# Criss-cross attention on one core: row tiles among the value products, column tiles of neighbouring columns

**Profile.** One profiled execution on the slowest core, in us unless ns is written; L12 is line 12 of the kernel. 1 busy time (PEld: TensorE's weight loads), 2 busy tenths in 40 slices (PEclk: granted clock), 3 DMA queues, 4 the chain that ended last, 5 costly groups with the idle time before them and its releaser, 6 DMA issues.

```text
span 3427.8 us, 68434 instructions
## 1 busy us (share of the span) xinstructions
PE 3074.1 (90%) x24064; PEld 2653.3 (77%) x24064; DVE 2292.3 (67%) x2809; ACT 1955.8 (57%) x3347; POOL 1410.9 (41%) x871
## 2 busy tenths in 40 slices
PE   5989989899898998989889898898989989899896
PEld 5787877878777787887878777787777877778776
DVE  6567675776757767577565775757667576575755
ACT  4646556465564655656556555565645656466563
POOL 4334344343444433443344533445334453344432
PEclk9999999999999999999999999999999999999998
DMA  5383563836539265492644927448274483735736
GB/s 151 79 271 109 173 208 85 292 88 182 192 91 308 70 196 178 94 316 64 210 161 91 317 65 227 147 108 295 66 242 133 123 276 71 260 114 140 254 77 219
DMA packets 526677, 577.79 MB, mean 169 GB/s; under 512 B 49632, under 2 KB 443360, under 8 KB 526304
## 3 DMA queue, kind: packets, MB, share of 16 engines
q1 hardware_dynamic: 505824, 539.41, 51.0%
q10 hardware_dynamic: 20480, 33.57, 3.8%
HBM read 270.80 MB, written 268.44 MB: 157 GB/s over the span
## 4 chain that ended last, share of the span: by engine, by line
PE 64%; issue 9%; DMA 8%; DVE 7%; ACT 5%; POOL 4%; ACTq 2%; SPq 1%; DVEq 0%; POOLq 0%
PE ps L416 15%; PE ps L417 14%; PE ps L418 14%; DMA v_ring<-v_dram 6%; PE ps L470 6%; PE ps L471 6%; PE ps L520 4%; PE ps L522 3%; PE ps L521 3%; POOL split_lo L314 2%; DVE xs L773 2%; ACTq L549 2%; ACT split_hi L542 2%; DVE split_lo L314 1%; DVE more_lo L314 1%
## 5 line engine op out<-in xcount | busy, mean ns | idle before, releaser
L314 POOL TENSOR_TENSOR split_lo<-xs,split_hi 128x1024 fp32r<-128x1024 f32 x288 | 753.0, 2615 | 1343.4 <-ACT split_hi L542 1335.2
L416 PE MATMUL ps<-wv_hi,split_hi 128*128 128x512 f32 x2048 | 819.6, 400 | 11.6 <-POOL split_lo L314 11.6
L723 DVE SCALAR_TENSOR_TENSOR v_rows<-ps,v_mul,v_rows 128x512 f16<-128x512 f32 x512 | 375.1, 748 | 675.9 <-ACT v_rows L601 672.0
L417 PE MATMUL ps<-wv_lo,split_hi 128*128 128x512 f32 x2048 | 814.4, 398 | 0.0
L418 PE MATMUL ps<-wv_hi,split_lo 128*128 128x512 f32 x2048 | 806.3, 394 | 0.0
L601 ACT ACTIVATE v_rows<-ps,v_mul 128x512 f16<-128x512 f32 x512 | 346.4, 683 | 412.1 <-PE ps L418 410.9
L542 ACT ACTIVATE split_hi<-xs 128x1024 fp32r<-128x1024 f32 x368 | 386.3, 1054 | 337.2 <-PE ps L418 250.5
L520 PE MATMUL ps<-pt,v_ring 128*128 128x128 f16 x2048 | 377.7, 228 | 123.8 <-DMA v_ring<-v_dram 110.2
L783 DVE SCALAR_TENSOR_TENSOR xs<-ps,out_mul,xs 128x512 f32<-128x512 f32 x512 | 365.8, 779 | 177.8 <-PE ps L522 176.9
L416 PEld LDWEIGHTS ps<-wv_hi,split_hi 128*128 128x128 f32 x2048 | 387.2, 189 | 112.0 <-DVE v_rows L723 18.5
L418 PEld LDWEIGHTS ps<-wv_hi,split_lo 128*128 128x128 f32 x2048 | 384.5, 188 | 98.0
(11 more groups left out here) (94 smaller groups left out, 6234.5 us busy)
## 6 DMA issues: line engine op xcount, KB each, us to landing
xs<-x_dram SPq DMA_DIRECT2D x256, 512.0 KB, 8.8
v_dram<-v_rows SPq DMA_DIRECT2D x2048, 64.0 KB, 2.1
v_ring<-v_dram SPq DMA_DIRECT2D x256, 512.0 KB, 5.6
out_dram<-xs SPq DMA_DIRECT2D x256, 512.0 KB, 7.1
k_high<-k_high ACTq DMA_DIRECT2D x128, 128.0 KB, 2.5
k_low<-k_low ACTq DMA_DIRECT2D x128, 128.0 KB, 2.8
wv_t_sb<-wv_t_dram SPq DMA_DIRECT2D x1, 1024.0 KB, 7.2
wv_sb<-wv_dram SPq DMA_DIRECT2D x1, 1024.0 KB, 10.7
```

The lines of the kernel that those rows point to most:

```text
L314: eng.tensor_tensor(by_row(slot("lo", s)), x_tiles(m, rows_of(s)), by_row(slot("hi", s)).bitcast(F32), ALU.subtract).then_inc(lo_split_poo ...
L416: pe.matmul(dst, lh, rh, start=(c == 0), stop=False)
L417: pe.matmul(dst, lh, rl, start=False, stop=False)
L723: dve.scalar_tensor_tensor(out=v_tile(m, t)[:, :, P:2 * P], in0=v_bank(t), scalar=v_mul[:, 0:1], in1=v_tile(m, t)[:, :, 0:P], op0=ALU.mult ...
```

**Old kernel.**

| What | Value |
|---|---|
| time, median of 3 runs | 3431.18 us |
| the profiled execution: its time / its span | 3429.63 us / 3427.8 us |
| busy share of the span: PE, DVE, ACT, POOL | 90%, 67%, 57%, 41% |
| TensorE's mean granted clock | 0.975 |
| PE busy / DVE busy / DMA share, 1060 to 1065 us (column tiles) | 1.66 us / 0.00 us / 0.84, clock 0.51 |
| the same, 1110 to 1115 us (QK stage) | 3.82 us / 4.79 us / 1.03 |
| the same, 1145 to 1150 us (scores) | 5.00 us / 0.00 us / 0.01 |
| the same, 1225 to 1230 us (value products) | 5.00 us / 1.14 us / 0.42 |
| the same, 1245 to 1250 us (row tiles) | 4.75 us / 5.00 us / 0.44 |

**Task.**

```python
q = einsum('bchw,oc->bohw', x, Wq) + bq      # 64 channels
k = einsum('bchw,oc->bohw', x, Wk) + bk      # 64 channels
v = einsum('bchw,oc->bohw', x, Wv) + bv      # 512 channels
e_h = einsum('bchw,bcgw->bhwg', q, k)        # keys of the same column
e_h = where(eye(64)[:, None, :], -1e30, e_h) # a pixel is not its own column key
e_w = einsum('bchw,bchu->bhwu', q, k)        # keys of the same row
att = softmax(concatenate([e_h, e_w], axis=3), axis=3)
out_h = einsum('bcgw,bhwg->bchw', v, att[..., :64])
out_w = einsum('bchu,bhwu->bchw', v, att[..., 64:])
out = gamma[0] * (out_h + out_w) + x
```

**Change tried.** Row tiles are applied within the value loop: from value tile 20 on, two row tiles follow each value tile (24 in all), and their additions follow on VectorE. The probabilities of the row sets are transposed behind value tiles 17, 19, 23 and 27. Loads of five of the eight parts of the next x are issued among the stores of the values; two more come behind the first four column loads. Value tiles have three PSUM banks in place of four, row tiles four, column tiles three pairs. A column tile now holds columns 2t, 2t+1 of four neighbouring columns per pair of tiles, where it held columns t, t+1 of both halves of the width. So `col_keys` reads keys in runs of four, the two additions of a column pair become one of 1024 elements, and queries are written with even and odd columns apart. The maximum of |x| (`largest`) is taken for three parts among the additions of the image before, for three in the QK stage and for two behind it, where it was one in the QK stage and seven behind it.

```diff
-    EXP_AT = 5
+    EXP_AT = 4
+    LOAD_AT_TILE = {22: 0, 24: 1, 26: 2, 28: 3, 30: 4}
-    BEHIND_V = [("col", 0), ("x", 0), ("col", 1), ("x", 1), ("col", 2), ("x", 2), ("col", 3), ("x", 3), ("x", 4)] + \
-        [("col", n) for n in range(RING, HALF // 2)] + [("x", 5), ("x", 6)]
+    BEHIND_V = [("col", n) for n in range(RING)] + [("x", 5), ("x", 6)] + \
+        [("col", n) for n in range(RING, HALF // 2)]
-    SETS_AT = (24, 28)
+    SET_BEHIND = {17: 0, 19: 1, 23: 2, 27: 3}
+    ROWS_FROM = 20
+    ROWS_BESIDE = 2 * (HALF - ROWS_FROM)
+    ROW_BANKS = 4
-    EARLY_AMAX = 1
+    LARGEST_AT_COLUMN = {8: 0, 16: 1, 24: 2}
+    LARGEST_IN_QK = {1: 3, 3: 4, 5: 5}
+    LARGEST_LATE = (6, 7)
-        V_BANKS = 4
-        OUT_BANKS = (0, 1, 2, 3, 6, 7)
+        V_BANKS = 3
+        COL_BANKS = (0, 2, 6)
...
         def col_keys(t, part):
-            return ap(part[:, t:t + 1], [(HALF, 2), (1, 2), (W, H)])
+            return ap(part[:, 2 * t:2 * t + 1], [(W, H), (1, 4)])
...
@@ sync, image
                     for a in range(2):
                         for side in range(2):
-                            first = 64 * a + HALF * side
+                            first = 64 * a + side
                             sp.dma_start(v_dram[side, 2 * t + a, 0:HALF, :].rearrange("w (c s) -> w c s", c=CH),
-                                         v_tile(m, t)[first:first + HALF]).then_inc(v_stored, 16)
-                sp.wait_ge(v_stored, b * (HALF * 64) + HALF * 64)
-                sp.wait_ge(pt_lo, b * len(APPLY) + 2)
+                                         v_tile(m, t)[first:first + W - side:2]).then_inc(v_stored[t // ROWS], 16)
+                    if following and t in LOAD_AT_TILE:
+                        next_unit(b, m, LOAD_AT_TILE[t])
+                for part in v_stored:
+                    sp.wait_ge(part, b * (ROWS * 64) + ROWS * 64)
+                sp.wait_ge(pt_lo, b * len(APPLY) + SETS)
...
@@ tensor, image
-                v_tiles(b, EARLY, SETS_AT[0])
-                pe.wait_ge(probs, b * 2 + 1)
-                transposes(0)
-                v_tiles(b, *SETS_AT)
-                transposes(1)
-                v_tiles(b, SETS_AT[1], HALF)
-                pe.wait_ge(probs, b * 2 + 2)
-                for g, (kind, n) in enumerate(APPLY):
-                    if 2 <= g + 1 < len(APPLY):
-                        transposes(g + 1)
...
+                for t in range(EARLY, HALF):
+                    v_tiles(b, t, t + 1)
+                    if t in SET_BEHIND:
+                        transposes(SET_BEHIND[t])
+                    if t >= ROWS_FROM:
+                        apply(2 * (t - ROWS_FROM))
+                        apply(2 * (t - ROWS_FROM) + 1)
+                transposes(SETS)
+                for i in range(ROWS_BESIDE, TILES):
+                    if i >= COL_FROM and i % SET == 0 and i // SET + 1 < len(APPLY):
+                        transposes(i // SET + 1)
+                    apply(i)
...
@@ scalar, column scores to SBUF
-                    tile_step, half_step = (P, 64) if n < GROUPS else (64, P)
+                    tile_step, half_step, step = (P, 64, 1) if n < GROUPS else (2, 1, 4)
...
@@ vector, image
-                    for lo, dst, high in ((0, q_parts[64:128], q_parts[0:64]),
-                                          (64, k_low[m][64:128], k_high[m][64:128])):
-                        last = dve.scalar_tensor_tensor(
...
+                    for e in range(2):
+                        dve.scalar_tensor_tensor(
+                            out=by_parity(q_parts[64:128], i)[:, :, e, :],
...
+                    if i in LARGEST_IN_QK:
+                        largest(b, m, LARGEST_IN_QK[i])
+                for i in LARGEST_LATE:
+                    largest(b, m, i)
...
+                        if t >= ROWS_FROM:
+                            add_row(2 * (t - ROWS_FROM))
+                            add_row(2 * (t - ROWS_FROM) + 1)
...
-                    for a in range(2):
-                        place = ap(xs[m][:, 0, 0, HALF * a + t:HALF * a + t + 1], [(W, CH * H), (1, 2)])
-                        sums = ap(ps[:, OUT_BANKS[i % OUTS], 256 * a:256 * a + 1], [(1, 256), (512, 2)])
-                        dve.scalar_tensor_tensor(out=place, in0=sums, scalar=out_mul[:, 0:1], in1=place,
-                                                 op0=ALU.mult, op1=ALU.add).then_inc(added, 1)
+                    place = ap(xs[m][:, 0, 0, 2 * t:2 * t + 1], [(W, CH * H), (1, 4)])
+                    sums = ap(ps[:, out_bank(i), 0:1], [(1, 256), (256, 4)])
+                    dve.scalar_tensor_tensor(out=place, in0=sums, scalar=out_mul[:, 0:1], in1=place,
+                                             op0=ALU.mult, op1=ALU.add).then_inc(added, 2)
+                    if following and t in LARGEST_AT_COLUMN:
+                        largest(b + 1, 1 - m, LARGEST_AT_COLUMN[t])
```

More of the change, by code:

```diff
@@ L208, in criss_cross @@
         v_lo = sem("v_lo")
-        v_stored = sem("v_stored")
+        v_stored = [sem(f"v_stored{i}") for i in range(UNITS)]
         col_loaded = [sem(f"col_loaded{i}") for i in range(RING)]
@@ L266, in over_line, with out_bank @@
             return stats[:].unsqueeze(2).to_broadcast([P, HALF, 64])
+        def out_bank(i):
+            return i % ROW_BANKS if i < COL_FROM else COL_BANKS[(i - COL_FROM) // 2 % 3] + i % 2
         def v_bank(t):
@@ L272, in pt_bank @@
         def pt_bank(g):
-            return S_BANK + g if g < 2 else PT_BANK + g % 2
+            return 7 if g < SETS else 4 + g % 2
         def transposed(g, a, k):
-            pairs = ps[64 * k:64 * k + 64, pt_bank(g), :].rearrange("p (i n) -> p i n", n=P)
-            return pairs[:, :, 64 * a:64 * a + 64]
+            pairs = ps[64 * k:64 * k + 64, pt_bank(g), 64 * a:64 * a + 1]
+            return ap(pairs, [(P, SET // 2), (1, HALF), (HALF, 2)] if g < SETS else [(P, SET // 2), (2, HALF), (1, 2)])
         def placed(g, part, a, k):
             pairs = pt[64 * a:64 * a + 64, g % 2, part].rearrange("p (i k) n -> p i k n", k=2)
-            return pairs[:, :, k, 64 * a:64 * a + 64]
+            return pairs[:, :, k, 64 * a:64 * a + 64].rearrange("p i (j e) -> p i j e", e=2)
         def whole(g):
-            return pt_first[:, g] if g < 2 else pt_whole[:, g % 2]
+            return (pt_first if g < SETS else pt_whole)[:, g % 2]
         def placed_whole(g, a, k):
-            return whole(g)[64 * a:64 * a + 64].rearrange("p (i k) n -> p i k n", k=2)[:, :, k]
+            return whole(g)[64 * a:64 * a + 64].rearrange("p (i k) (j e) -> p i k j e", k=2, e=2)[:, :, k]
         def by_pool(s):
@@ L360, in next_unit @@
                 sp.wait_ge(out_mm, b * TILES + ROWS * (i + 1))
+                sp.wait_ge(v_stored[i], b * (ROWS * 64) + ROWS * 64)
                 load(b + 1, 1 - m, i)
@@ L432, in v_tiles @@
                         pe.wait_ge(v_lo, b * HALF + t - V_BANKS + 1)
-                    elif t >= V_BANKS - 2:
-                        pe.wait_ge(qk_lo, b * UNITS + UNITS - (V_BANKS - 1 - t))
+                    elif t >= EARLY:
+                        pe.wait_ge(qk_lo, b * UNITS + UNITS - 1)
                     last = products(ps[:, V_BANK + t % V_BANKS, :],
@@ L476, in transposes @@
                     src = s_row if kind == "row" else s_col
-                    if g in (2, 3):
-                        pe.wait_ge(v_lo, b * HALF + HALF - V_BANKS + g % 2 + 1)
+                    pe.wait_ge(probs, b * 2 + (1 if kind == "row" else 2))
+                    if 1 <= g < SETS:
+                        pe.wait_ge(pt_out, b * len(APPLY) + g)
+                    elif g in (SETS, SETS + 1):
+                        pe.wait_ge(v_lo, b * HALF + HALF - 1 + g % 2)
                     for k in range(SET // 2):
@@ L483, in transposes, with apply @@
                     last.then_inc(pt_mm, 1)
-                v_tiles(b, EARLY, SETS_AT[0])
-                pe.wait_ge(probs, b * 2 + 1)
-                transposes(0)
-                v_tiles(b, *SETS_AT)
-                transposes(1)
-                v_tiles(b, SETS_AT[1], HALF)
-                pe.wait_ge(probs, b * 2 + 2)
-                for g, (kind, n) in enumerate(APPLY):
-                    if 2 <= g + 1 < len(APPLY):
-                        transposes(g + 1)
[L495 to L505, removed]
+                def apply(i):
+                    g, k = divmod(i, SET)
+                    kind, n = APPLY[g]
+                    t = SET * n + k
+                    if k == 0:
+                        pe.wait_ge(pt_hi, b * len(APPLY) + g + 1)
+                        pe.wait_ge(pt_lo, b * len(APPLY) + g + 1)
+                    if kind == "row":
+                        pe.wait_ge(v_lo, b * HALF + t + 1)
+                        if t >= ROW_BANKS:
+                            pe.wait_ge(added, b * TILES + t - ROW_BANKS + 1)
+                        v = v_tile(m, t)
+                    else:
+                        turn, place = divmod(t // 2, RING)
```

(108 more changed lines are left out.)

7 lines of the change are left out of this document (4 added, 3 removed).

**Predicted.** TensorE was taken to bound value products and scores, VectorE row tiles and nearly QK, loads the column tiles. Scores -10.5, tail with moved rows -5, QK +3.5 gave -12 us per image, x 16 = -192: 3238 us; predicted 3235 (3140 to 3345).

**Effect.** Change in run time: +3.3%.

The changed kernel takes 3547.51 us (median of 4 runs, 3544.63 to 3554.19); the kernel before takes 3434.74 us over the same four rounds. The ratio is 1.0331, 95% interval 1.0303 to 1.0359: slower by about 113 us, or 7 us per image.

What follows compares the result with a forecast made beforehand.

Steps and rivals of the forecast that it cites:

- column scores: Score stage: keys in runs of four bring 64 matmuls from 0.29 to near 0.12 us each, 10.5 us less per image.
- 24 row tiles in the value stage: Value stage: 24 row tiles at 0.67 us add 16 us of TensorE, where VectorE has room.
- the tail: End of value products to last column addition: about 59 us before, 38 us after, most waiting for loads gone.
- QK stage: VectorE, busy 4.79 of 5 us there, gets two more maxima of 2.28 us: 3 to 4 us more.
- its rival of about 3500 us: Column scores stay at 0.29 us, three value banks stall value products some 6 us per image; slower at all: 0.07.
- the limit at 32 us: Tail: VectorE bounds, with 16 additions of at most 1.56 us and three maxima of 2.28 us, about 32 us.

Runs made afterwards that it cites:

- the repaired kernel: Changed kernel with four value banks, row tiles from value tile 22, all five maxima behind QK, x parts 4 to 6 behind all column loads: 3273.13 us, 0.9543 of before.

**Why the prediction was wrong.**

The prediction was 3235 us (3140 to 3345) with 0.90 for faster; the measured time is 3547.5 us against 3434.7 us. The main cause: the gain of the column layout is there, but the work that was moved with it costs more. The new column layout alone, put into the kernel before, took 3266.3 us; with row tiles, loads of x and maxima moved as well it is 281 us more. Three placements make up nearly all of that: with row tiles begun two value tiles later and four value banks, the maxima behind the QK stage, and the last loads of x behind the column loads, the changed kernel took 3273.1 us.

Per image the forecast added up -10.5 us (column scores), +16 us (24 row tiles in the value stage), -21 us (the tail, from the end of the values to the last column addition) and +3.5 us (QK stage) to -12 us. In the means of the traces these are -8.6, +22.5, -10.3 and +4.8 us, and an image takes 7.6 us more. The forecast's -192 us lead to 3239 us, not to the 3238 us it gives, which changes nothing.

**Column scores, forecast 10.5 us per image less: right, somewhat too large.** They fell by 8.6 us. The pace is 0.15 us per matmul, not the 0.12 us of the row scores (0.28 us on average before). The Trainium skill, SBUF — State Buffer, in the section on the port swizzle, states that a 16-byte line holds four float32 values and that strides within it are free. This case agrees with most of it: single elements 64 apart cost 0.28 us, runs of four 0.15 us, but neighbours 0.12 us, and what the last 0.03 us are was not tried.

**Row tiles into the value stage "where VectorE has room", 16 us there: the step that failed first.** The value stage (value tiles 2 to 31 with all that stands among them) grew by 22.5 us, and what failed is the overlap: it was taken to be free of waits. VectorE had room on average, but the row tiles fall due at value tile 20, their transpositions behind tile 17, and they need the softmax that VectorE computes among the value tiles. In the changed kernel the softmax sums kept VectorE from emptying the PSUM banks into which TensorE writes the values for 9.1 us, TensorE stood for 3.87 us, and the clock was granted at 0.50 for the 4 us behind that. A fourth value bank did not help: the time rose to 3586.2 us, because TensorE then waited 4.0 us per image before the first transposition for the same softmax. With the fourth bank and the row tiles and their transpositions two value tiles (5.6 us) later, the value stage fell from 108.56 to 100.60 us, 2.7 us of it because four row tiles fewer stand in it. The prediction named a stall of 6 us by three banks, close to the 6.5 us that the stage took beyond its forecast, but only in its rival of about 3500 us, together with column scores that stay slow, and took it to be a matter of banks.

**The tail, forecast at 38 us from the end of the values to the last addition: the step that failed most.** In one image it took 49 us (1074.3 to 1123.3 us), and 48.6 us in the mean, where it was 58.9 us before. The 8 row tiles left there were counted as 6 us and the column tiles as following at once, with most of the waiting gone. But the first column tile came 12.8 us behind the values: the last values have to land in DRAM before the first column load is issued, 8.7 us behind the last value matmul in that image, and then be read back. The 32 row tiles of before (23.6 us) had covered that; so the waiting for loads did not go, and 5.0 us of it per image now stand before the first column tile, where it was 0.3 us. So 16 us of row work was put into the value stage to save 11.6 us behind it. And the column tiles took 33.2 us, as long as before (33.0 us): 2 MB of x in front of the fifth column load made TensorE wait 5.05 us there in that image. With these loads behind the column loads the column tiles took 28.4 us and the kernel 3475.0 us. VectorE, forecast as the limit at 32 us, had 27 us of work there (16 additions of 1.28 us and three maxima of 2.28 us).

**QK stage, forecast 3 to 4 us more: right in kind, about 1 us too small.** It grew by 4.8 us. The layout alone accounts for 0.6 us of it, which the forecast left out; taking the three maxima out of the stage brought 4.2 us back, and the kernel to 3482.7 us. Behind the stage they were free: the shorter scores still covered them.

**What moving the row tiles could bring at all.** With the losses repaired the kernel with moved rows and the one with the layout alone take the same time within their intervals (3273.1 and 3266.3 us), so moving them brought nothing that these runs can show. A likely reason is that row tiles cost TensorE about the same wherever they stand: where VectorE's additions bound them it was 0.74 us per tile (23.6 us for 32), against 0.67 us by the pace of their matmuls, and the 20 in the value stage of the repaired kernel made it 15.6 us longer than with the layout alone, 0.78 us each.

**What to carry to other kernels.**

Before work is moved into a stage "with room", look up when its inputs are ready there: in an engine's fixed order one operation that waits for a late input holds everything behind it, and here a spare buffer only moved the wait to the next such operation (3.9 us before a value tile, then 4.0 us before a transposition). Ask also what the moved work was covering where it stood; here it was the way of the last values through DRAM and back. And put parts of one change on the chip alone: the layout was worth 5% by itself, hidden under losses of 8%.

**What the runs showed of the hardware.**

An operation on VectorE that takes 0.19 us in the kernel before, the sum of two 128x32 float32 tiles, took 2.2 us in the changed kernel in all 16 images (mean 193 and 2198 ns). Its group in the kernel before, and GpSimd's timeline of the changed kernel beside it:

```profile
L754 DVE TENSOR_TENSOR mj_row<-m_row,t_row 128x32 f32<-128x32 f32 x16 | 3.1, 193 | 0.6
1223.11 2.37 POOL L327 TENSOR_TENSOR split_lo<-xs,split_hi 128x1024 fp32r<-128x1024 f32 x1 [2.43 <-ACT split_hi L570]
```

In the image shown, GpSimd's split (the low part of 128x1024 elements of x) runs from 1223.11 to 1225.48 us, and the sum from 1223.33 to 1225.52 us: it ends when the other does. That lengthened the 9.1 us block by 2 us. In the kernel with the three repairs the sum still takes 2.24 us, so this is not what the repairs removed. The operations it hits are those with two inputs in SBUF: in the changed kernel VectorE's own splits of 128x1024 elements take 1.22 us alone and up to 3.4 us where GpSimd was at work first, while a maximum over 128x2048, with one input, takes 2.28 us either way. The Trainium skill, GPSIMD Engine Reference, section Architecture, states that GpSimd's SBUF ports are shared with VectorE. The trace fits that; no run here moved GpSimd's work alone, so how much of the 3.87 us wait is due to it stays open.

TensorE's wait of 3.87 us in the value stage cost more than its length: the matmuls behind it started 0.43 us apart, not 0.23 us, while the granted clock was 0.50.
